# Matmul operands of an adjacency kernel at multiples of 2,048 bytes in SBUF

**Profile.** One profiled execution on the slowest core, in us unless ns is written; L12 is line 12 of the kernel. 1 busy time (PEld: TensorE's weight loads), 2 busy tenths in 40 slices (PEclk: granted clock), 3 DMA queues, 4 the chain that ended last, 5 costly groups with the idle time before them and its releaser, 6 DMA issues.

```text
span 411.6 us, 5182 instructions
## 1 busy us (share of the span) xinstructions
PE 404.7 (98%) x1781; PEld 332.0 (81%) x1781; DVE 257.3 (62%) x410; ACT 201.9 (49%) x247; POOL 15.0 (4%) x24
## 2 busy tenths in 40 slices
PE   8999999999999999999999999999999999999994
PEld 5888888888888888888888888888888888888883
DVE  4988786367662876618666396644866368663364
ACT  5875654455444544445543464435744355344122
POOL 1005300000000000000000000000000000000000
PEclk9999999999999999999999999999999999999999
DMA  7998785348543485435844267441964428641000
GB/s 275 401 402 306 213 285 169 103 135 290 172 150 107 168 295 161 153 102 178 283 138 154 88 231 253 153 153 51 295 199 152 144 93 288 207 153 51 2 26 25
DMA packets 23033, 74.12 MB, mean 180 GB/s; under 512 B 2608, under 2 KB 4016, under 8 KB 23024
## 3 DMA queue, kind: packets, MB, share of 16 engines
q1 hardware_dynamic: 21744, 71.51, 51.5%
q0 software_dynamic: 560, 1.84, 1.3%
q10 hardware_dynamic: 720, 0.66, 0.5%
HBM read 71.90 MB, written 2.10 MB: 180 GB/s over the span
## 4 chain that ended last, share of the span: by engine, by line
PE 98%; DVE 1%; POOL 0%; issue 0%; DVEq 0%; ACT 0%; POOLq 0%
PE acc L313 27%; PE acc L314 27%; PE acc L315 27%; PE mlp L341 3%; PE mlp L339 3%; PE mlp L340 2%; PE acc L326 1%; PE acc L329 1%; PE spare L421 1%; PE acc L333 1%; PE merged L341 1%; PE merged L339 1%; PE merged L340 1%; PE turned L354 1%; PE spare L368 0%; PE merged L379 0%
## 5 line engine op out<-in xcount | busy, mean ns | idle before, releaser
L313 PE MATMUL acc<-a_hi,x_hi 128*128 128x512 f32 x496 | 194.1, 391 | 0.0
L314 PE MATMUL acc<-a_hi,x_lo 128*128 128x512 f32 x496 | 193.6, 390 | 0.0
L315 PE MATMUL acc<-a_lo,x_hi 128*128 128x512 f32 x496 | 193.1, 389 | 0.0
L600 DVE TENSOR_TENSOR a_lo<-a_in,a_hi 128x1024 fp32r<-128x1024 f32 x124 | 151.7, 1236 | 58.2 <-ACT a_hi L461 57.0
L461 ACT CAST a_hi<-a_in 128x1024 fp32r<-128x1024 f32 x124 | 127.7, 1047 | 32.1 <-DMA a_in<-adj_t 30.8
L315 PEld LDWEIGHTS acc<-a_lo,x_hi 128*128 128x128 f32 x496 | 93.1, 188 | 19.9
L314 PEld LDWEIGHTS acc<-a_hi,x_lo 128*128 128x128 f32 x496 | 93.1, 188 | 19.8
L313 PEld LDWEIGHTS acc<-a_hi,x_hi 128*128 128x128 f32 x496 | 93.1, 188 | 19.8
L481 ACT ACTIVATE h<-mlp,params_sb 128x512 f32<-128x512 f32 x44 | 30.4, 692 | 88.6 <-PE mlp L341 88.6
L605 DVE CAST h_hi<-h 128x512 fp32r<-128x512 f32 x59 | 25.1, 426 | 60.9 <-ACT h L481 53.9
L609 DVE TENSOR_TENSOR h_lo<-h,h_hi 128x512 fp32r<-128x512 f32 x59 | 40.9, 693 | 2.0
(11 more groups left out here) (78 smaller groups left out, 170.2 us busy)
## 6 DMA issues: line engine op xcount, KB each, us to landing
a_in<-adj_t SPq DMA_DIRECT2D x124, 512.0 KB, 4.0
a_in<-adj_t SPq DMA_DIRECT2D x8, 256.0 KB, 5.8
out<-normed POOLq DMA_DIRECT2D x7, 256.0 KB, 4.5
x_sb<-x SPq DMA_DIRECT2D x6, 256.0 KB, 6.2
x_in<-x SPq DMA_DIRECT2D x6, 256.0 KB, 5.8
w_in<-wts SPq DMA_DIRECT2D x1, 512.0 KB, 7.1
x_sb<-x ACTq DMA_DIRECT2D x2, 128.0 KB, 4.7
x_in<-x ACTq DMA_DIRECT2D x2, 128.0 KB, 5.2
```

What stands on the lines that cost most here:

```text
L313: nc.tensor.matmul(acc[b][:, :], xh, ah, start=(t == 0), stop=False)
L314: nc.tensor.matmul(acc[b][:, :], xl, ah, start=False, stop=False)
L315: last = nc.tensor.matmul(acc[b][:, :], xh, al, start=False, stop=(t == T - 1))
L600: nc.vector.tensor_tensor(a_lo[:, s, :], a_in[:, g % LOADS, :], a_hi[:, s, :].bitcast(F32), ALU.subtract).then_inc(a_lo_ready, 1)
```

**Timings so far.**

| what | value |
|---|---|
| time, median of 3 | 413.14 us |
| profiled execution, own time | 413.34 us |
| its span, first to last instruction | 411.6 us |
| TensorE busy (matmuls) | 404.7 us, 98% |
| TensorE weight loads | 332.0 us, 81% |
| VectorE busy | 257.3 us, 62% |
| ScalarE busy | 201.9 us, 49% |
| mean granted TensorE clock | 0.998 of full speed |
| moved by DMA | 74.12 MB, mean 180 GB/s |

**Task.**

```python
def conv(x, a, eps, W, b):             # a is 4096 x 4096, x is 4096 x 128, float32
    ax = a @ x
    h = ax + (1.0 + eps[0]) * ax
    for i in range(3):
        h = relu(h @ W[i].T + b[i])
    return h
out1 = conv(x,  adj, eps1, W1, b1)
out2 = conv(x2, adj, eps2, W2, b2)
r = concatenate((out1, out2), axis=1) @ Wm.T + bm
result = layernorm(x + r)              # over the 128 columns, eps 1e-5
```

**Change tried.** All tensors of SBUF keep their sizes. A tile of 480 float32 (1,920 bytes a partition) that nothing uses is allocated first. The large tensors, whose sizes in bytes are multiples of 2,048, follow; `h`, `h_hi`, `h_lo` move ahead of `resid`, and `merged_sb`, `y`, `normed` and `zeros` stand before `ident`. The small ones (`params_sb`, the statistics, `gain`, `ln_eps`) come last. The instructions are the same.

```diff
+ROW_PAD = 480
...
+        sb("row_start", [P, ROW_PAD])
         x1_sb = sb("x1_sb", [P, T * D])
         x2_in = sb("x2_in", [P, 2 * XCOLS])
         x_hi = sb("x_hi", [P, 2, T * D], F32R)
...
         w_lo = sb("w_lo", [P, NW, D], F32R)
-        params_sb = sb("params_sb", [P, NPAR])
+        h = sb("h", [P, 2, COLS])
+        h_hi = sb("h_hi", [P, 2, COLS], F32R)
+        h_lo = sb("h_lo", [P, 2, COLS], F32R)
         resid = sb("resid", [P, COLS])
         resid_hi = sb("resid_hi", [P, COLS], F32R)
         resid_lo = sb("resid_lo", [P, COLS], F32R)
-        gain = sb("gain", [P, 2])
+        merged_sb = sb("merged_sb", [P, COLS])
+        y = sb("y", [P, COLS])
+        normed = sb("normed", [P, COLS])
+        zeros = sb("zeros", [P, COLS], F32R)
         ident = sb("ident", [P, P])
         ident_r = sb("ident_r", [P, P], F32R)
-        ln_eps = sb("ln_eps", [P, 1])
-        zeros = sb("zeros", [P, COLS], F32R)
-        h = sb("h", [P, 2, COLS])
-        h_hi = sb("h_hi", [P, 2, COLS], F32R)
-        h_lo = sb("h_lo", [P, 2, COLS], F32R)
-        merged_sb = sb("merged_sb", [P, COLS])
-        y = sb("y", [P, COLS])
+        params_sb = sb("params_sb", [P, NPAR])
...
-        normed = sb("normed", [P, COLS])
         neg_mean = sb("neg_mean", [P, TILES // 2])
+        gain = sb("gain", [P, 2])
+        ln_eps = sb("ln_eps", [P, 1])
```

**Estimate beforehand.** TensorE was taken to bound the kernel, without waits. Against the old 413.1 us, a gain of at most 2.7 us (410.4) and a slowdown of 5.9 us (419.0) were weighed; the forecast was 412.8 us, almost unchanged, range 406.0 to 414.6.

**Effect.** Faster: a run takes 0.57% less time than it did.

The kernel takes 410.9 us (median of 6, 410.46 to 411.39) against 413.24 us of the kernel before (median of 6): a ratio of 0.9943, 95% interval 0.9932 to 0.9953. That is 2.3 us less, with an interval of 1.9 to 2.8 us.

The account below looks back on a forecast made before the run.

Parts of the forecast that it names:

- within 0.2%: Whole kernel: time stays within 0.2% of the old 413.1 us, chance 0.46.
- a case that had been given 0.38: Whole kernel: faster by over 0.2%, chance 0.38.
- TensorE sets the end and an address can act only through the spacing of matmuls: Whole kernel: TensorE, busy 404.7 of 411.6 us, never waits; addresses change only how far apart consecutive matmuls start.
- The fixed loss of some 13 ns in every matmul is not tied to the row: All matmuls: some 13.5 ns lost in each, 24 us in all, fixed for each instruction, whatever its length or boundary crossing.
- What addresses could take away is the part above quiet gaps: Chunk's long matmuls: 228.2 ns against about 226.7 in quiet stretches; 1.5 ns over 1,781, at most 2.7 us, ending at 410.4.
- The step that failed: Layers' mlp matmuls: h_hi and h_lo lie at another offset, yet spacing is 0.23 us like those of acc.
- The way to a slower end: Operands at the same row place meet more often: a third of matmuls at 0.24 us, cost 5.9 us, ending at 419.0.

**Why the prediction was right, and where it gave the gain too little weight.**

The prediction named 412.8 us, 406.0 to 414.6, with "within 0.2%" the likeliest (0.46); the time was 410.9 us, inside the range, and the kernel is faster by 0.57%, a case that had been given 0.38. No term that the sum kept reached down to the 406.0.

**The main cause.** Before the change, the tiles that stream through TensorE in the layers (`h_hi`, `h_lo`) lay at another place modulo 256 bytes than the stationary tiles, 128 bytes apart: 1,792 against 128 modulo 2,048. Each layer's three matmuls, with the five behind them, took 40 ns too much in the spacing of their starts, each merge 47 ns. 45 x 40.3 + 7 x 47.0 ns = 2.1 us, of a measured 2.3 (1.9 to 2.8). In the new layout the distance is zero, and the gaps of layers and merges are 226.7 ns. Three runs show it: with `h`, `h_hi` and `h_lo` alone moved by 384 bytes, to the place of the others, the kernel took 411.2 us, the same gain; with one branch's three tiles put back at the old distance in the new layout, that branch's layers paid 40 ns again and the other branch's, at another distance, none; with the features moved 128 bytes away from the adjacency tiles, all of the accumulation paid and the kernel took 420.9 us.

**TensorE sets the end and an address can act only through the spacing of matmuls: right.** The other engines' busy times hardly moved (VectorE 257.3 us both times, ScalarE 201.9 and 202.2), the chunk became 0.29 us shorter, and TensorE has no wait in the steady part.

**The fixed loss of some 13 ns in every matmul is not tied to the row: right.** It was read from 256-column matmuls that lose as much as long ones. With no operand crossing a multiple of 2,048, the quiet gap is still 226.7 ns where 512 columns need 213.3 at 2.4 GHz. With every large operand at 1,792 the time is 410.97 us, so the crossing costs nothing.
The Trainium skill ("Advanced Engine Details and Errata", "Miscellaneous Facts") puts a fast weight load of this chip at about 35 cycles, which at 2.4 GHz would be an estimated 14.6 ns, near this loss of 13.3 ns. No run here took the weight loads away, whose own records last 188 ns, so that the two are the same thing is not shown.

**What addresses could take away is the part above quiet gaps: right as a bound, and it came true.** It was read from a chunk's 228.2 ns a matmul against 226.7 in quiet stretches, and put at 1.5 ns for each of 1,781 matmuls, at most 2.7 us, ending at 410.4. A chunk's 216 long matmuls came to (49.45 - 0.44)/216 = 226.9 ns, and the time to 410.9. Multiplying by 1,781 was slightly too much, since the first chunk has no layers.

**The step that failed** was the reading that the layers' matmuls are spaced like those of the accumulation, every 0.23 us, although their tiles lie at another offset. With it the 1.5 ns belonged to no operand that the change moves, and no change became the likeliest case. Rows with two decimals hide the difference: 234, 224 and 237 ns are 0.23, 0.22 and 0.24 us. The page had the mark in its mean durations, 395, 387 and 398 ns for the three matmuls of a layer beside 389 to 391 for the accumulation. An excess which repeats that exactly, in layer after layer, is a reason to suspect the instruction and its operands, and that is what a change of addresses can remove.

**The way to a slower end had the sign wrong.** It was thought that operands at the same place in every row meet more often, at a price of 5.9 us. It is the other way round here: tiles at the same place modulo 256 do not disturb each other, and tiles 128 apart do. The worst layout that was run costs 10 us; that the 5.9 us, a third of the matmuls at 10 ns more, is of the same order is chance.

**What to carry to other kernels.**

Where TensorE is full, as here with fp32r matmuls of 512 columns and a weight load before each, keep the streamed tile and the stationary tile that is loaded while it streams at the same place modulo 256 bytes: a small tensor allocated between them (548 bytes of parameters, a column of constants) can shift them apart, and nothing in the program shows it. It is cheap to look for: take the distance between starts of consecutive matmuls, by operand, to the nanosecond; where a value above the quiet one repeats exactly at one pair of tiles, move one of the two and measure. Whole multiples of 2,048 are one way to get there, and no better than any other common place that was tried (0, 128, 1,792).

**What the runs showed of the hardware.**

- Distances between streamed and stationary tile of 0, 1,024 and 1,792 bytes cost nothing; 128 and 1,664 cost. All fit one rule, modulo 256: no cost at 0, a cost at 128. All distances that were run are multiples of 128; others, such as 32 or 64, were given to no layer or accumulation, so where the cost sets in is open. A hint is in the transposes: with the identity tile at 736 and `merged_sb` at 1,792, which is 32 modulo 256, sixteen gaps from the second one before them on took 3,213 ns, and 3,202 with both at one place, some 11 ns a chunk; other small tiles moved with them, so the cause is not shown.
- The cost is not proportional. A single matmul off costs 7 ns, two in a row 20, three 40, six in a merge 47; in a steady stream it is (50.67 - 49.45)/216 = 5.6 ns each. After three, the gaps stay long for five matmuls that are not themselves off. The same five gaps stand behind the transposes in the kernel after, where nothing is off (231, 236, 228, 233, 231 ns), so this tail looks like the settling of the stream after any disturbance and not like a matter of addresses. Its mechanism was not found out.
- What the streamed tile meets is, by the gaps, the stationary tile that is loaded for the next matmul, not its own. The record of that load begins 3 ns (median) after the start of the matmul that streams. With the features 128 bytes off the adjacency tiles, and the weights of the layers not, nine of 45 layers have quiet gaps of 227 ns behind the last matmul of the accumulation and the first two of the layer, and 233 ns behind the third, during which a feature tile is loaded. No layout was built to test this alone.
- 128 bytes of place cost 2.4% (410.9 to 420.9 us) with the mean granted clock unchanged, 0.997 and 0.996.
